# The weighted sum of two experts' rows, moved into the block that computes the rows

**Trace summary.** How to read it: one execution, slowest core, us unless ns; L and a number is a source line. 1 busy time by engine, 2 the same in 40 slices (tenths; PEclk the granted TensorE clock), 3 DMA queues, 4 the chain that set the end, 5 groups by cost and what they waited for, 6 DMA issues and landing times. The chain is left out here.

```text
span 3332.6 us, 85684 instructions
## 1 busy us (share of the span) xinstructions
PE 2700.9 (81%) x28352; PEld 2170.8 (65%) x28352; DVE 2145.6 (64%) x5990; ACT 1559.9 (47%) x4541; POOL 1618.5 (49%) x2714
## 2 busy tenths in 40 slices
PE   6999999997666219987999999999997776676695
PEld 4666666665555119976777777777776665565474
DVE  4666676675799616655776667767675554676444
ACT  4666666664565103332444344344443555666242
POOL 2545445453477750017777677777762221222442
PEclk9999999998888559997999899999998898888797
DMA  2000000000011446651111111111100002000123
GB/s 92 26 19 19 25 19 25 19 20 7 28 51 50 162 122 180 172 153 31 36 35 29 34 29 36 35 30 35 30 28 1 2 0 83 14 16 18 47 60 104
DMA packets 156940, 160.15 MB, mean 48 GB/s; under 512 B 22704, under 2 KB 135728, under 8 KB 155952
## 3 DMA queue, kind: packets, MB, share of 16 engines
q1 hardware_dynamic: 85376, 79.95, 8.3%
q0 software_dynamic: 20736, 42.64, 4.3%
q10 hardware_dynamic: 50608, 34.75, 3.3%
HBM read 103.56 MB, written 53.69 MB: 47 GB/s over the span
## 5 line engine op out<-in xcount | busy, mean ns | idle before, releaser
L1937 POOL DMA_INDIRECT y_picked<-f_ys,idy x256 | 246.7, 964 | 308.0 <-POOLq L98 265.9
L1804 ACT ACTIVATE y_prob<-y_ps_s,y_mx 128x514 f32<-128x514 f32 x256 | 176.5, 689 | 453.0 <-DVE y_mx L2012 453.0
L2325 POOL DMA_INDIRECT f_xs<-acc,f_idx x256 | 264.0, 1031 | 131.0 <-issue 80.8
L1097 ACT ACTIVATE x_prob<-x_ps_s,x_mx 128x289 f32<-128x289 f32 x512 | 252.4, 498 | 125.1 <-DVE x_mx L1332 124.1
L1618 PEld LDWEIGHTS y_ps_o<-y_v,y_pT 128*128 128x128 f32 x2048 | 251.2, 193 | 60.2 <-issue 42.6
L1618 PE MATMUL y_ps_o<-y_v,y_pT 128*128 128x64 f32 x2048 | 274.5, 277 | 10.8 <-DVE y_om L2105 9.5
L1332 DVE TENSOR_REDUCE x_mx<-x_ps_s 128x2 f32<-128x578 f32 x256 | 192.6, 752 | 80.5 <-PE x_ps_s L899 80.5
L1339 DVE COPY x_pT<-x_ps_t 128x512 f32<-128x512 f32 x256 | 175.6, 686 | 67.7 <-PE x_ps_t L913 63.2
L1812 ACT ACTIVATE y_pT<-y_ps_t 128x512 f32<-128x512 f32 x256 | 152.8, 597 | 141.0 <-PE y_ps_t L1604 140.8
L2012 DVE TENSOR_REDUCE y_mx<-y_ps_s 128x1 f32<-128x514 f32 x256 | 175.8, 687 | 66.2 <-PE y_ps_s L1590 64.3
L1887 POOL TENSOR_TENSOR y_ka<-y_ka,y_ka_sin 128x257 f32<-128x257 f32 x128 | 139.3, 1089 | 131.4 <-DVE y_ka_sin L2022 131.4
(11 more groups left out here) (494 smaller groups left out, 8340.5 us busy)
## 6 DMA issues: line engine op xcount, KB each, us to landing
fe_xg<-f_xs SPq DMA_DIRECT2D x320, 64.0 KB, 2.2
f_ys<-fe_yk ACTq DMA_DIRECT2D x160, 128.0 KB, 2.4
x_ctxT<-ctx_dram SPq DMA_DIRECT2D x32, 514.0 KB, 3.6
y_ctxT<-ctx_dram SPq DMA_DIRECT2D x32, 514.0 KB, 3.6
f_weights<-w_one_dram ACTq DMA_DIRECT2D x1, 10240.0 KB, 29.6
ge_xg<-g_xs SPq DMA_DIRECT2D x72, 66.0 KB, 1.9
f_xs<-acc,f_idx POOLq DMA_INDIRECT x256
y_picked<-f_ys,idy POOLq DMA_INDIRECT x256, 2.6
```

The source lines that it names most:

```text
L1097: ins = act.activation(prob[:, p, g, :], ps_s[:, gg, 0:KEYS], ACT.Exp, bias=mx[:, p, g:g + 1], accum_out=den[:, s, b, gg:gg + 1])
L1804: ins = act.activation(prob[:, p, :, :], ps_s[:, 2 * p:2 * p + 2, 0:M], ACT.Exp, bias=mx[:, p:p + 1], accum_out=den[:, s, b, p:p + 1])
L1937: pool.indirect_dma_start(out=picked[:, t % 2, k * D:(k + 1) * D], out_offset=None, in_=ys, in_offset=bass.IndirectOffsetOnAxis(ap=idy[:, ...
L2325: pool.indirect_dma_start(out=self.xs, out_offset=bass.IndirectOffsetOnAxis(ap=self.idx[:, t, k:k + 1], axis=0), in_=row, in_offset=None). ...
```

**Starting point.**

| what | value |
|---|---|
| median of three runs | 3326.66 us |
| the profiled execution | 3334.38 us |
| its span | 3332.6 us |
| TensorE, VectorE, ScalarE, GpSimd busy | 81%, 64%, 47%, 49% of the span |
| last scatter of the expert block issued | 3295.26 us |
| first read of the rows issued | 3304.50 us |
| first and last weighted add start | 3308.37 us, 3328.91 us |

**Task.**

```python
        logits = h @ gate_w + gate_b
        topv, topi = jax.lax.top_k(logits, TOPK)
        gw = jax.nn.softmax(topv, axis=-1)
        ew = jnp.sum(jax.nn.one_hot(topi, E, dtype=h.dtype) * gw[..., None], axis=1)
        hid = jax.nn.relu(jnp.einsum('td,edf->etf', h, W1) + b1[:, None, :])
        out_e = jnp.einsum('etf,efd->etd', hid, W2) + b2[:, None, :]
        moe = jnp.einsum('etd,te->td', out_e, ew)
        return x + moe.reshape(B, S, D)
```

**Modification.** The second program block is gone. Its work stands at the end of the queues of the first one: SyncE and ScalarE each wait for the scatters themselves and then issue the reads. ScalarE, behind its eight issues, multiplies the first choices by their share in place, a tile at a time. VectorE adds the weighed second choices to `acc`, four tiles in a row, and then the four tiles of first choices with one plain add of 512 columns.

```diff
+            def read_rows(eng, k):
+                for s in range(RING):
+                    eng.wait_ge(y_out[s].sem, y_out[s].upto(BLOCKS2 // RING - 1))
+                for n in range(TILES // RUN):
+                    eng.dma_start(picked[:, k, n * RUN:(n + 1) * RUN, :], parts[:, k, n * RUN:(n + 1) * RUN, :])\
+                        .then_inc(rows_in[k][n].sem, 16)
...
+                read_rows(sp, 0)
+                for n in range(TILES // RUN):
+                    sp.wait_ge(S["added"].sem, S["added"].upto(n))
+                    sp.dma_start(table[:, n * RUN:(n + 1) * RUN, :], acc[:, n * RUN:(n + 1) * RUN, :])\
+                        .then_inc(stored.sem, 16)
+                sp.wait_ge(stored.sem, stored.upto(TILES // RUN - 1))
...
+                read_rows(act, 1)
+                for t in range(TILES):
+                    if t % RUN == 0:
+                        act.wait_ge(rows_in[0][t // RUN].sem, rows_in[0][t // RUN].upto(0))
+                    act.activation(picked[:, 0, t, :], picked[:, 0, t, :], ACT.Copy, scale=share[:, t, 0:1])\
+                        .then_inc(S["weighed"].sem, 1)
...
-                for s in range(RING):
-                    pool.wait_ge(y_out[s].sem, y_out[s].upto(BLOCKS2 // RING - 1))
...
-        release(nc, S.values(), x_in, y_out, [held])
...
-                for t in range(TILES):
-                    if t % RUN == 0:
-                        dve.wait_ge(rows_in[t // RUN].sem, rows_in[t // RUN].upto(0))
-                    dve.scalar_tensor_tensor(acc[:, t, :], picked[:, 0, t, :], share[:, t, 0:1], acc[:, t, :], ALU.mult,
-                                             ALU.add).then_inc(S["halved"].sem, 1)
-                    dve.wait_ge(S["halved"].sem, S["halved"].upto(t))
-                    dve.scalar_tensor_tensor(acc[:, t, :], picked[:, 1, t, :], share[:, t, 1:2], acc[:, t, :], ALU.mult,
-                                             ALU.add).then_inc(S["added"].sem, 1)
...
+                dve.wait_ge(S["summed"].sem, S["summed"].upto(0))
                 for n in range(TILES // RUN):
...
+                    four = slice(n * RUN, (n + 1) * RUN)
+                    dve.wait_ge(rows_in[1][n].sem, rows_in[1][n].upto(0))
+                    for t in range(n * RUN, (n + 1) * RUN):
+                        dve.scalar_tensor_tensor(acc[:, t, :], picked[:, 1, t, :], share[:, t, 1:2], acc[:, t, :],
+                                                 ALU.mult, ALU.add).then_inc(S["added_one"].sem, 1)
+                    dve.wait_ge(S["added_one"].sem, S["added_one"].upto((n + 1) * RUN - 1))
+                    dve.wait_ge(S["weighed"].sem, S["weighed"].upto((n + 1) * RUN - 1))
+                    dve.tensor_tensor(acc[:, four, :], acc[:, four, :], picked[:, 0, four, :], ALU.add)\
+                        .then_inc(S["added"].sem, 1)
```

More of the change, by code:

```diff
@@ L2670, in experts_two @@
         place_blocks(nc, sh, r, lambda act: None)
-        S = signals(nc, "ge", "xT_turned xT up_made up_kept h_turned hid down_made y_kept placed")
+        S = signals(nc, "ge", "xT_turned xT up_made up_kept h_turned hid down_made y_kept placed summed weighed added_one "
+                    "added")
+        RUN = 4
+        rows_in = [[Signal(nc.alloc_semaphore(name=f"ge_rows_in{k}_{n}"), 16) for n in range(TILES // RUN)]
+                   for k in range(TOP2)]
+        stored = Signal(nc.alloc_semaphore(name="ge_stored"), 16)
         x_in = [Signal(nc.alloc_semaphore(name=f"ge_x_in{s}"), 16) for s in range(RING)]
@@ L2681, in experts_two @@
             xT, up_s, hid = sbi("xT", 2, P), sbi("up", 2, K, P), sbi("hid", 2, K, P)
+            picked = sbi("picked", TOP2, TILES, D)
+            parts = ys[0:TOP2 * B * N, :].rearrange("(k t p) d -> p k t d", k=TOP2, p=P)
+            table = out.rearrange("(t p) d -> p t d", p=P)
             ps_x, ps_u, ps_h, ps_y = (inner.enter_context(nc.psum_tensor(f"ge_ps_{n}", [P, 2, WIDE], FP32))
@@ L2775, in _ @@
                         relu(j + 1)
+                read_rows(act, 1)
[4 more added lines that the diff above has]
+                        .then_inc(S["weighed"].sem, 1)
             @block.gpsimd
             def _(pool):
-                pool.tensor_tensor(acc[:, :, :], acc[:, :, :], x[:, :, :], ALU.add)
+                pool.tensor_tensor(acc[:, :, :], acc[:, :, :], x[:, :, :], ALU.add).then_inc(S["summed"].sem, 1)
                 for j in range(BLOCKS2):
@@ L2826, in _ @@
                         keep_y(j)
-        release(nc, S.values(), x_in, y_out, [held])
[L2829 to L2837, removed]
-                for n in range(TILES // RUN):
[L2839 to L2843, removed]
-                for t in range(TILES):
-                    if t % RUN == 0:
-                        dve.wait_ge(rows_in[t // RUN].sem, rows_in[t // RUN].upto(0))
-                    dve.scalar_tensor_tensor(acc[:, t, :], picked[:, 0, t, :], share[:, t, 0:1], acc[:, t, :], ALU.mult,
-                                             ALU.add).then_inc(S["halved"].sem, 1)
-                    dve.wait_ge(S["halved"].sem, S["halved"].upto(t))
-                    dve.scalar_tensor_tensor(acc[:, t, :], picked[:, 1, t, :], share[:, t, 1:2], acc[:, t, :], ALU.mult,
-                                             ALU.add).then_inc(S["added"].sem, 1)
[L2853 to L2863, removed]
@@ L2864, in experts_two @@
-    release(nc, S.values(), rows_in, [stored])
+                dve.wait_ge(S["summed"].sem, S["summed"].upto(0))
+                for n in range(TILES // RUN):
+                    four = slice(n * RUN, (n + 1) * RUN)
[7 more added lines that the diff above has]
+                        .then_inc(S["added"].sem, 1)
@@ L2867 @@
+    release(nc, S.values(), x_in, y_out, *rows_in, [held, stored])
 A_CFG = dict(q="a_q", k="a_k", v="a_v", o="a_o", bq="a_bq", bk="a_bk", bv="a_bv", bo="a_bo")
```

**Forecast.** VectorE bounds the last 37 us: reads at 3298.0, four tiles weighed near 3306.8, one add and seven 1.8 us rounds to 3320.0, 3.3 us behind: span 3323.3, 9.3 us less. Predicted 3317.5 us, 8 in 10 between 3313 and 3321.5.

**Outcome.** Change in run time: -0.33%.

The changed kernel takes 3318.41 us in the median of 9 runs (3314.13 to 3324.92), the kernel before beside it 3327.31 us. These two medians lie 8.9 us apart and give a ratio of 0.9973. The ratio on record is 0.9967 with a 95% interval of 0.9956 to 0.9978, that is 7.3 to 14.6 us less; against the 35 further runs of the kernel before that stand beside the experiments, with a median of 3329.24 us, the changed kernel's median is 10.8 us less. Whether it is more or less than 0.3% faster stays undecided, since 0.997 lies inside the interval.

What follows compares the result with a forecast made beforehand.

Steps and rivals of the forecast that it cites:

- The seam is worth 6.5 us: Between the last scatter's landing and the reads: block's end and semaphore release, 6.5 us (3298.0 to 3304.5), removed, all on the path.
- Four tiles cost VectorE 1.8 us in place of 2.6: VectorE's sum at the end: four independent weighted adds about 1.15 us, one 128x512 add some 0.65; 1.8 in place of 2.6.
- ScalarE gives part of it back, since it weighs only behind its eight read issues: ScalarE's eight issues take 7.54 us, holding it until 3305.5; VectorE idle from about 3303.0 until four weighed near 3306.8.
- A weighing costs 0.3 to 0.46 us: On ScalarE, behind its read issues: weighing one tile takes 0.3 to 0.46 us, by the 128x128 row.
- the forecast's other case: ScalarE's weighing sets the end: at 0.46 us each near 3320.9; at 0.76 or more, slower, near 3328 us, chance 0.02.
- Without ScalarE's issues the saving would be about 13 us: If ScalarE's issues did not hold weighing back, about 13 us saved; carries most of the 0.41 for over 0.3% faster.

**Why the prediction held, and where its terms were off.**

The main cause of the 8.9 us between the medians is the seam between the two program blocks: with the second block joined to the first, the reads follow the last scatter's issue by 2.3 us in place of 9.2. With that alone, and the adds as before, the stretch from the last scatter's issue to the end took 30.8 us in place of 37.3; these 6.6 us are three quarters of the 8.7 us by which the change shortens it. The other quarter is VectorE's shorter chain of adds, less what ScalarE's read issues hold back. The stretch is read from one profiled execution of each kernel; the timed ratios, 0.9977 for the joined block alone (0.9965 to 0.9988) and 0.9967 for the change (0.9956 to 0.9978), do not separate the two. Which part of the old seam (GpSimd's waits, the clearing of semaphores, the barrier) took how much was not taken apart.

Point by point:

- *The seam is worth 6.5 us.* It was worth 6.9. The old kernel's reads came 9.24 us behind the last scatter's issue, the new one's 2.31, which is the scatter's landing (2.23 us) and hardly more. The forecast had put that landing some 2.7 us behind the issue.
- *Four tiles cost VectorE 1.8 us in place of 2.6.* Measured 1.78, and 13.1 us for all from the first plain add, where 13.25 were forecast. The 128x512 add took 691 ns, where 0.65 us was taken from a row of 0.69 us with its operand in PSUM. Four independent weighted adds took 1.14 us, where 1.15 was forecast.
- *ScalarE gives part of it back, since it weighs only behind its eight read issues.* This is the step that decides between 9 and 13 us of gain, and it was right in kind and 1 us too small: the issues took 8.35 us and not 7.54, and the first plain add came 9.8 us behind the first read, not 8.8. VectorE stood idle for 4.3 us. With the new adds alone, in two blocks, the stretch gained only 2.1 us, though VectorE's adds had become 7.8 us shorter.
- *A weighing costs 0.3 to 0.46 us.* The row that the forecast went by shows 0.46, and none shows its lower end. An instruction took 385 ns, but the next one started 293 ns after it: (9.48 - 0.385) / 31. So ScalarE, once free, outran VectorE: it was through at 3314.69 us, and VectorE at 3319.71, so the forecast's other case, in which ScalarE's weighing sets the end, did not come. The Trainium skill, "ScalarE: Activation LUTs" (section "What ACT_TABLE_LOAD costs"), gives 186 ns + 0.833 ns a column and some 93 ns for a per-partition operand, with back-to-back instructions overlapping by some 93 ns; an estimate worked out from it for 128 columns is 386 ns each and 293 ns from start to start, and the trace agrees with both.
- *Without ScalarE's issues the saving would be about 13 us.* This step failed in both forms that were run. With all sixteen reads issued by SyncE the stretch was 10.6 us shorter than before, and with ScalarE's eight issued by GpSimd 8.7 us, no better than the change itself. The forecast took the hold away and left the rest in place. With SyncE alone the first plain add did come 4.99 us behind the first read, but VectorE then waited 1.20 us for rows, and the end came 4.91 us behind the last add in place of 3.39. With GpSimd the flow went to the wrong rows: in three microseconds GpSimd's queue moved 0.76 MB, with second choices, and SyncE's 0.12 MB, with the first choices for which ScalarE waited 4.71 us and VectorE, behind it, 2.17 us.

The errors of the terms offset: 0.4 us more from the seam, 1.0 us more held back, 0.1 us off the adds. The forecast of 9.3 us less stands beside 8.73 in the stretch and 8.9 in the medians, with 3317.5 us forecast and 3318.41 measured. That the two come so close is in part luck: the errors offset, and the timed gain is known only to lie between 7.3 and 14.6 us. The forecast gave 0.57 to a time within 0.3% of before and 0.41 to one faster by more; which of them came is not settled, because the interval reaches to both sides of 0.3%.

**What to carry to other kernels.**

Between two program blocks look at the gap from the last instruction of the one to the first of the next: here it was 9.2 us where the data needed 2.3, and each engine can wait for what it needs itself. When work is moved to an engine that also issues DMAs, add its issues to the start of the work: the 9 us of weighing ran on an engine that was otherwise idle, but they stood behind some 8 us of issues, and with the new adds in two blocks 5.5 of the 7.8 us that VectorE saved went to that and to weighing the first four tiles. And taking a hold away is worth only what the next limit leaves; price the arrival of the rows, queue by queue, before counting the whole hold as gain.

The rows also suggest a form that was not run: VectorE's 64 weighted adds in the joined block, ordered so that the two of a tile do not follow each other, with no weighing on ScalarE. Four independent ones took 1.14 us at 344 ns each, so they start 0.265 us apart, and 64 take some 17.0 us. With 2.3 us of seam, 4.2 us to the first add and 3.4 us behind the last, the stretch would be some 26.9 us, against 28.6 for the change. This is an estimate, and it holds only if the rows keep up.

**What the runs showed of the hardware.**

Issues are not of one price. The chain of waits of the changed kernel shows ScalarE's eight reads of 256 KB one by one (start, us, what):

```profile
3296.82 0.45 ACTq L2698
3297.29 0.55 ACTq L2698
3297.87 0.53 ACTq L2698
3298.43 0.53 ACTq L2698
3298.99 0.85 ACTq L2698
3299.87 1.67 ACTq L2698
3301.56 2.14 ACTq L2698
3303.73 1.44 ACTq L2698
```

The busy share of the DMA engines in 40 equal slices from 3296.8 to 3312 us, in tenths:

```profile
DMA  0016669999999999999999999999999999999999
```

The first four issues take half a microsecond each and are through at 3298.96, while the engines are at most six tenths busy. The later ones take up to 2.14 us, and from 3299.08 on the engines are busy over nine tenths of each slice. That the full engines hold the issuing one back is argued from this, not tried by itself. The Trainium skill, "DMA: Bandwidth & Descriptors" (section "Issuing engines are not separate DMA queues"), says that issuing from several engines saves only the time that it takes to issue, "which is usually small relative to the DMA itself". The first half agrees with the runs in the whole flow: with all sixteen reads issued by SyncE, which took 13.03 us, the engines moved 263 GB/s in the mean of 15.6 us, and with two issuing engines 265 GB/s in the mean of 15.2 us. The time of the issues was not small here: in the chain that ended last ScalarE's issues are the largest entry by line from 3285 us on, with 20.9%.

The issuing engine also decided whose rows came first. With ScalarE's eight reads issued by GpSimd, GpSimd's queue moved 231 packets with 0.76 MB in three microseconds, and SyncE's beside it 248 packets with 0.12 MB.

The reads themselves were slower in the joined block. The DMA view of 40 equal slices of the stretch, first for the kernel with the new adds in two blocks (3296.2 to 3310 us), then for the change (3296.8 to 3312 us):

```profile
GB/s 0 0 0 132 177 132 212 272 331 349 340 352 344 336 327 335 344 340 352 337 353 347 344 344 344 349 340 352 338 352 340 352 341 347 347 341 352 343 346 333
```

```profile
GB/s 0 0 32 129 179 164 326 344 342 344 294 295 284 294 286 292 291 290 290 291 291 287 292 286 296 288 292 287 288 292 288 294 287 295 286 291 303 282 299 299
```

Both reach 344 GB/s, but in the change the rate drops to some 290 after four microseconds and stays there until 3312 us; from 3312.8 on it is some 345 again. It drops to 290 in the joined block with the old adds too, so the weighing is not the reason. The two forms differ, among other things, in how soon the reads follow the scatters and in where the rows' tile lies in SBUF; neither was tried, and the cause stays open. ScalarE's eight issues took 7.5 and 7.9 us in the two-block kernels, and 8.3 and 8.35 in the joined ones; that the slower flow is the reason is not shown.
